# Attention scores of a transformer on eight Trainium2 cores: the two heads of a pair scored in one visit, with the low-part passes on 64 rows in each half of the array

## The chip, the cores and the metric

The kernel runs on the 8 cores of one Trainium2 chip. The time is the device time of the slowest core in microseconds (us). The cores don't exchange data: four of them work on each of the two batch entries. A granted TensorE clock of 1.00 in the profile stands for 2.4 GHz, 0.50 for 1.2 GHz.

## What is computed

The reference is a state-space scan block followed by four transformer layers, each with attention and a mixture of experts. The change touches the attention scores alone.

```python
x = layernorm(x + scan_block(x))            # 2 x 1024 x 128
for l in range(4):                          # NH, NKV, HD = 16, 4, 64
    h = rms(x, ln1_w[l])
    q, k, v = rope(h @ wq[l]), rope(h @ wk[l]), h @ wv[l]     # k, v shared by 4 query heads
    scores = einsum('bhqd,bhkd->bhqk', q, k) / sqrt(HD) + causal_bias
    attn = softmax(scores)
    x = clip(x + einsum('bhqk,bhkd->bhqd', attn, v) @ wo[l], -100, 100)
    x = clip(x + moe(rms(x, ln2_w[l])), -100, 100)            # 8 experts, top 2
```

## The kernel before

**Units.** In layers 0 to 2 every core computes the attention of its whole batch entry (1024 tokens, 8 tiles of 128). A unit is one query tile of one head against its `nk` key tiles: `nk` is `qt + 1`, 1 to 8. `QUADS` lists the order of (key head, query tile); each entry is four units, two pairs `p` of two heads `hh`. The 64 units with `nk` up to 4 come first in each of these layers, the 64 with `nk` from 5 to 8 after them. The last layer works on the core's own 256 queries: 16 units with `nk` 4 and 16 with `nk` 8. So 208 of the 416 units, which is 104 pairs, have `nk` up to `CT` = 4: 48 pairs are scored 256 columns wide (`nk` 1 and 2), 24 are 384 wide, and 32 are 512 wide (24 in layers 0 to 2, 8 in the last layer).

**A score in split precision.** q and k are kept as a rounded high part and a low part. A head has 64 rows, so the weights of a unit, a slice of `qs`, hold the high part in one half of the 128 rows (rows 0 to 63 for the first head of a pair, 64 to 127 for the second) and the low part in the other half. `k_hi` and `k_lo` hold the same 64 rows twice, one copy in each half. A matmul of `qs` with `k_hi` (L1895) gives (q_hi + q_lo) k_hi, a second with `k_lo` (L1897) adds (q_hi + q_lo) k_lo, and a third (L1902, bf16) adds the causal mask through an identity.

**Order.** `make_schedule` writes a list of slots by hand. One slot holds one unit; side work (projections of q and k, values, output projection) is put in slots by the tables `POSITIONS`. Each engine walks the slots in order, with semaphores between engines. In slot k TensorE does `scores` of the unit (L1895, L1897, L1902), then `transposes` of the unit three slots earlier (L1918), in each fourth slot `times_values` (L1932, two 64-column halves of the array), and last the side work (`fill_side`: L1801 to L1803, L1832, L1859). VectorE (DVE) does `maximum` of the unit (L1505), then the division by the row sum of the unit before (L1512, L1516) and parts of the side work; ScalarE (ACT) does the exponential (L1127) and copies the transposed tiles out (L1111).

**Buffers.** `ps_s` has four banks. A unit with `nk` up to 4 takes one, so it waits (`s_e`) for the exponential of the unit four before it; a larger unit takes two. `s_s` counts finished scores; `maximum` waits for it.

The scan before the layers already has matmuls on 64 rows of the array: L1739 in `decays` and L1763 in `products`, with 128-row matmuls (L1735, L1737) around them.

Of the kernel before, what the change touches and what calls it, by code (L numbers as in the profile page):

```python
# [17 lines left out]
P = 128  # L18
# [7 lines left out]
CT = CW // P  # L26
# [13 lines left out]
LAYERS, NH, NKV, HD, FF, NE = 4, 16, 4, 64, 256, 8  # L40
LAST = LAYERS - 1
# [142 lines left out]
def numbered(what):  # L184

    found = [(k, what(s)) for k, s in enumerate(SLOTS) if what(s) is not None]
    return {thing: n for n, (_, thing) in enumerate(found)}, [k for k, _ in found]


def of_kind(field, kind):  # L190
    return lambda s: s[field] if s[field] and s[field][0] == kind else None


UNIT, UNIT_SLOT = numbered(of_kind("main", "unit"))
# [20 lines left out]
def place_scores():  # L215


    used, places = [-1] * 4, []
    for n, u in enumerate(UNITS):
        sets = [(b,) for b in range(4)] if u[6] <= CT else [(0, 1), (2, 3)]  # L220
        banks = min(sets, key=lambda bs: (max(used[b] for b in bs), bs))
        places.append((banks[0], max(used[b] for b in banks)))
        for b in banks:
            used[b] = n
    return places


SCORES = place_scores()


def first_unit(l):

    return sum(u[1] < l for u in UNITS)


def first_gu(l):
    return sum(m[1] < l for m in GUS)
# [13 lines left out]
def main_at(k, kind):  # L251
    m = SLOTS[k]["main"] if 0 <= k < NS else None
    return m if m and m[0] == kind else None
# [34 lines left out]
def query_slot(l, g, c):  # L288

    return g % 2 if l == LAST else (l * len(BLOCKS) + BLOCKS.index((g, c))) % QUERY_SLOTS  # L290
# [25 lines left out]
def build(nc, u_tok, u_feat, w_in, conv_w, w_scan_out, rope, rope_own, mask_own, select_own, w_attn, w_o, w_layer,  # L316
          w_gate_up, w_down, out):
    with ExitStack() as ctx:
        def sb(name, shape, dt=F32):
            return ctx.enter_context(nc.sbuf_tensor(name, shape, dt))  # L320

        def sem(name):
            return ctx.enter_context(nc.semaphore(name))
# [16 lines left out]
        mask_b = sb("mask_b", [P, CW], BF16)  # L340
# [11 lines left out]
        qs = sb("qs", [P, QUERY_SLOTS, REP, CW], F32R)  # L352
        k_hi = sb("k_hi", [P, NKV, SEQ], F32R)
        k_lo = sb("k_lo", [P, NKV, SEQ], F32R)
# [5 lines left out]
        ident_b = sb("ident_b", [P, P], BF16)  # L360
        causal_b = sb("causal_b", [P, P], BF16)
# [120 lines left out]
        def bank(i):  # L482
            if i < 4:
                return ps_s[:, i // 2, (i % 2) * CW:(i % 2 + 1) * CW]
            return (ps_t if i < 6 else ps_o)[:, i % 2, :]
# [4 lines left out]
        def scores_of(n, lo, hi):  # L490
            return ps_scores[:, SCORES[n][0] * CW + lo:SCORES[n][0] * CW + hi]
# [89 lines left out]
        s_s = sem("s_s")  # L581
        s_m = sem("s_m")
        s_e = sem("s_e")
# [13 lines left out]
        s_a = sem("s_a")  # L597
# [1049 lines left out]
        def _(pe):  # L1647
# [14 lines left out]
            for t in range(NT):  # L1662
                fwd, bwd, w = 2 * t, NV - 1 - 2 * t, 4 * P + DI
                if fwd < bwd:
                    units = slice(fwd, bwd + 1, bwd - fwd)
                else:
                    units, w = slice(bwd, fwd + 1, fwd - bwd), w + SH
                ins = pe.matmul(step_bank[:, units, :], hT[:, t * P:(t + 1) * P], wsm[:, w:w + 2 * SH],
                                start=True, stop=True)
# [19 lines left out]
            for d in range(2):  # L1689
                pe.matmul(by_unit[0][:, :, d, :], tri[:, d, :], by_unit[1][:, :, d, :], start=True, stop=True)  # L1690
            pe.matmul(bank(7)[:, 2 * P:2 * P + NV * SH], ones, a_dt[:, :, :].rearrange("p v h -> p (v h)"),
                      start=True, stop=True).then_inc(s_cum, 1)
# [5 lines left out]
            for i in range(NT // 2):  # L1698
                for k in range(2):
                    t = 2 * i + k  # L1700
                    ins = pe.matmul(bank(i)[:, k * DI:(k + 1) * DI], hT[:, t * P:(t + 1) * P],
                                    wsm[:, 4 * P:4 * P + DI], start=True, stop=True)
# [3 lines left out]
            for t in range(NT):  # L1706
                for j in range(2):
                    ins = pe.matmul(bank(5)[:, 3 * P + t * SH:3 * P + (t + 1) * SH], xbT[:, j, t * P:(t + 1) * P],
                                    dw[:, j, :], start=(j == 0), stop=(j == 1))
# [5 lines left out]
            for n in range(NT):  # L1715
# [4 lines left out]
                for j in range(3):  # L1720
                    ins = pe.transpose(bank(n)[:, j * P:(j + 1) * P], xbT[:, j, t * P:(t + 1) * P], ident[:, :])
# [62 lines left out]
            for p in range(NT // 2 + 1):  # L1784
                if p < NT // 2:
                    transpose_gated(p)
                if p >= 1:
# [4 lines left out]
                    for k, t in enumerate(range(NT)[tiles_done(p - 1)]):  # L1792
                        for j in range(2):
                            ins = pe.matmul(bank(so_banks[p - 1])[:, k * P:(k + 1) * P], unT[:, j, t * P:(t + 1) * P],
                                            wout[:, j, :], start=(j == 0), stop=(j == 1))
# [75 lines left out]
            def scores(n):  # L1871
                _, l, g, qt, p, hh, nk = UNITS[n]
                c = qt // CT if l < LAST else 0
                if l < LAST:
                    need = [ITEM["qk", l, g, 0, c], ITEM["qk", l, g, 1 + p, c]]
                else:
                    need = [ITEM["qk", l, g, 0, qt]] + [
                        ITEM["qk", l, g, what, 0] for what, halves in OWN_QUERIES.items()
                        if qt in halves and ("qk", l, g, what, 0) in ITEM]

                assert all(ITEM_SLOT[i] + LAGS[ITEMS[i]][2] < UNIT_SLOT[n] for i in need), (UNITS[n], need)
                pe.wait_ge(s_lo, max(need) + 1)
                before = SCORES[n][1]
                if before >= 0:
                    pe.wait_ge(s_e, before + 1)
                if l > 0 and before < first_unit(l):
                    pe.wait_ge(s_a, first_gu(l) - (SCORES[n][0] < 2 and nk <= CT))
                if l == LAST:

                    pe.wait_ge(s_mask, 1)  # L1890
                q = qs[:, query_slot(l, g, c), 2 * p + hh, qt % CT * P:(qt % CT + 1) * P]
                for k0 in range(0, nk, CT):
                    w = max(min(nk - k0, CT), 2) * P
                    dst = scores_of(n, k0 * P, k0 * P + w)
                    pe.matmul(dst, q, k_hi[:, g, k0 * P:k0 * P + w], start=True, stop=False)  # L1895
                    last = k0 + CT >= nk
                    ins = pe.matmul(dst, q, k_lo[:, g, k0 * P:k0 * P + w], start=False, stop=not last)  # L1897
                    if last:
                        cols, mask = ((k0 * P, k0 * P + w), mask_b)
                        if l < LAST:  # L1900
                            cols, mask = (qt * P, (qt + 1) * P), causal_b
                        ins = pe.matmul(scores_of(n, *cols), ident_b[:, :], mask[:, :], start=False, stop=True)  # L1902
                ins.then_inc(s_s, 1)

            def transposes(n):
                l, nk = UNITS[n][1], UNITS[n][6]
# [65 lines left out]
            for k in range(NS):  # L1972
                if main_at(k, "gu"):
                    gate_up(GU[main_at(k, "gu")])
                if main_at(k, "unit"):
                    scores(UNIT[main_at(k, "unit")])
                u = main_at(k - LAG_T, "unit")
                if u:
                    transposes(UNIT[u])
                u = main_at(k - LAG_PV, "unit")  # L1980
                if u and UNIT[u] % 4 == 3:
                    times_values(UNIT[u])
                m = main_at(k - LAG_DOWN, "gu")
                if m and m[4] == 1:
                    down(GU[m])
                if side_at(k):
                    fill_side(side_at(k))
# [71 lines left out]
```

## Time and profile before

| | us |
|---|---|
| median of three runs | 1451.91 |
| lowest, highest | 1445.36, 1492.19 |
| span of the profiled execution, slowest core (6) | 1450.6 |
| spans of the 8 cores | 1433.5 to 1450.6 |
| TensorE busy on core 6 | 1291.2 |
| VectorE busy | 1080.8 |
| ScalarE busy | 987.9 |

The profile has no time of its own for the profiled execution beside its span; the span lies 1.3 us under the median. The profile counts a matmul as busy from its issue to its modelled end, so neighbouring matmuls overlap in it. The stretch of units with `nk` up to 4 lies at 157 to 269 us in layer 0, 538 to 646 in layer 1 and 913 to 1022 in layer 2; the last layer's units lie at 1306 to 1403.

### The profile page before, as it was taken

The page shows a single profiled execution, that of the slowest core. Times are in us where ns is not written, and L with a number is a line of the kernel's source. Part 1 is how long each engine was busy: PE and PEld are TensorE (multiplying, and loading weights), DVE is VectorE, ACT ScalarE, POOL GpSimd, SP SyncE. Part 2 cuts the span into 40 slices and gives each one's busy share as a digit, 9 for nine tenths or more (in the row PEclk, how much of TensorE's full clock was granted, in tenths as well). Part 3 has the DMA queues.
Part 4 walks back from the last instruction along what each step waited for, and adds up shares of the span by engine and source line. Part 5 has one row for each costly group of instructions (what it writes and reads, how often), then busy time and mean ns, then how long its engine had stood idle before and what let it go on. Part 6 is the DMA issues. An engine that isn't in the chain of part 4 may idle for free.

```text
span 1450.6 us, 25565 instructions; the slowest of 8 cores (1433.5 to 1450.6 us)
## 1 busy us (share of the span) xinstructions
PE 1291.2 (89%) x8371; PEld 981.5 (68%) x8371; DVE 1080.8 (75%) x2252; ACT 987.9 (68%) x2434; POOL 420.8 (29%) x368
## 2 busy tenths in 40 slices
PE   6896588899999988898999999888899999977996
PEld 3664466677777875666777787666677778865666
DVE  6556899987874588989877557999987773556964
ACT  3453576887875668688787666777878775645764
POOL 6142535210201373332120026453310101354402
PEclk9687799999999999899999999999999999988997
DMA  5000111100101232110010012211100101121100
GB/s 172 1 1 21 47 45 39 39 23 20 27 10 33 56 79 63 43 39 25 19 33 8 25 52 78 65 47 35 39 22 19 30 12 41 52 67 28 45 16 26
DMA packets 36225, 55.86 MB, mean 39 GB/s; under 512 B 7808, under 2 KB 17024, under 8 KB 35584
## 3 DMA queue, kind: packets, MB, share of 16 engines
q1 hardware_dynamic: 36096, 54.23, 13.8%
q8 instruction: 70, 1.15, 0.4%
q14 instruction: 59, 0.48, 0.1%
HBM read 32.05 MB, written 0.13 MB: 22 GB/s over the span
## 4 chain that ended last, share of the span: by engine, by line
PE 57%; DVE 22%; issue 10%; ACT 5%; POOL 4%; DMA 1%; SPq 1%; ACTq 0%; POOLq 0%; DVEq 0%
PE ps_o L1932 11%; PE ps_t L1918 10%; PE ps_s L1895 7%; DVE negmax L1505 5%; PE ps_s L1897 5%; DVE arena L1516 5%; PE ps_t L1968 4%; PE ps_s L1801 3%; PE ps_s L1803 2%; PE ps_s L1802 2%; DVE qs L1498 2%; PE ps_o L1859 2%; DVE arena L641 2%; ACT arena L1127 2%; POOL arena L901 2%
## 5 line engine op out<-in xcount | busy, mean ns | idle before, releaser
L1505 DVE TENSOR_REDUCE negmax<-ps_s 128x1 f32<-128x1024 f32 (+7 forms) x416 | 319.3, 768 | 109.0 <-PE ps_s L1902 106.9
L1127 ACT ACTIVATE arena<-ps_s,negmax 128x1024 f32<-128x1024 f32 (+7 forms) x416 | 317.8, 764 | 113.5 <-DVE negmax L1505 109.2
L1111 ACT ACTIVATE arena<-ps_t 128x512 f32<-128x512 f32 (+3 forms) x624 | 291.2, 507 | 61.0 <-PE ps_t L1918 59.9
L1918 PE MATMUL ps_t<-ident,arena 128*128 128x128 f32 x1920 | 291.2, 281 | 45.1 <-DVE arena L1516 37.4
L1895 PE MATMUL ps_s<-k_hi,qs 128*128 128x512 f32 (+2 forms) x624 | 256.0, 410 | 31.1 <-ACT arena L1127 20.2
L1516 DVE TENSOR_SCALAR arena<-arena,rrow 128x1024 f32<-128x1024 f32 (+7 forms) x416 | 271.1, 652 | 14.7
L1918 PEld LDWEIGHTS ps_t<-ident,arena 128*128 128x128 f32 x1920 | 212.7, 144 | 59.4 <-DVE arena L1516 49.1
L1932 PE MATMUL ps_o<-arena 128*64 128x256 f32 x1920 | 232.4, 387 | 0.0
L645 POOL TENSOR_TENSOR arena<-arena,sin_t 128x512 f32<-128x512 f32 x77 | 106.2, 1380 | 400.9 <-DMA arena<-arena 390.8
L1897 PE MATMUL ps_s<-k_lo,qs 128*128 128x512 f32 (+2 forms) x624 | 218.1, 356 | 0.0
L1895 PEld LDWEIGHTS ps_s<-k_hi,qs 128*128 128x128 f32 x624 | 121.0, 194 | 92.4 <-issue 73.5
L1932 PEld LDWEIGHTS ps_o<-arena 128*64 128x64 f32 x1920 | 129.5, 138 | 73.6 <-issue 16.9
L912 POOL TENSOR_TENSOR x<-x,arena 128x512 f32<-128x512 f32 x48 | 66.1, 1376 | 357.6 <-ACT arena L1155 357.6
L1528 DVE TENSOR_TENSOR arena<-arena,ps_s 128x512 f32<-128x512 f32 (+1 forms) x112 | 72.3, 647 | 112.3 <-ACT arena L1141 111.7
L1897 PEld LDWEIGHTS ps_s<-k_lo,qs 128*128 128x128 f32 x624 | 121.3, 194 | 12.5
L901 POOL TENSOR_TENSOR arena<-arena 128x512 f32<-128x512 f32 (+1 forms) x86 | 115.4, 1342 | 42.8 <-DVE arena L641 19.7
L1801 PE MATMUL ps_s<-h_hi,wg_hi 128*128 128x512 f32 (+1 forms) x224 | 92.3, 412 | 17.8 <-DVE wg_lo L1602 8.8
L1968 PEld LDWEIGHTS ps_t<-arena 128*128 128x128 f32 x832 | 100.9, 192 | 4.1 <-DVE arena L1528 0.2
L1968 PE MATMUL ps_t<-arena 128*128 128x128 f32 x832 | 102.2, 275 | 0.0
L1498 DVE TENSOR_TENSOR qs<-arena,qs 64x512 fp32r<-64x512 f32 (+2 forms) x120 | 85.8, 715 | 15.8 <-POOL arena L901 7.6
L1141 ACT ACTIVATE arena<-ps_s 128x512 f32<-128x512 f32 (+1 forms) x112 | 63.3, 570 | 48.4 <-PE ps_s L1803 48.2
L1155 ACT ACTIVATE arena<-ps_t,comb 128x128 f32<-128x128 f32 x208 | 59.8, 368 | 47.3 <-PE ps_t L1968 47.3
(224 smaller groups left out, 1975.0 us busy)
## 6 DMA issues: line engine op xcount, KB each, us to landing
arena<-arena SPq DMA_DIRECT2D x328, 64.0 KB, 2.0
arena<-w_gate_up SPq DMA_DIRECT2D x56, 256.0 KB, 2.7
wqkv<-w_attn SPq DMA_DIRECT2D x28, 192.0 KB, 2.4
arena<-w_down SPq DMA_DIRECT2D x4, 1024.0 KB, 6.1
wo<-w_o SPq DMA_DIRECT2D x28, 128.0 KB, 2.1
wlay<-w_layer SPq DMA_DIRECT2D x4, 133.0 KB, 4.9
hT<-u_feat SPq DMA_DIRECT2D x2, 256.0 KB, 4.4
x<-u_tok SPq DMA_DIRECT2D x1, 512.0 KB, 7.0
```

What stands on the lines that cost most here:

```text
L901: pool.tensor_tensor(item_of(ra, ev), item_of(ra, ev), item_of(rb, ev), ALU.add).then_inc(s_rs, 1)
L1111: act.activation(prob_t[:, quad, p, hh, k0:k1, :], ps_t[:, ch % 2, 0:(k1 - k0) * P].rearrange("p (k n) -> p k n", n=P), ACT.Copy).then_inc ...
L1127: act.activation(prob[:, n % R_PROB, 0:w], scores_of(n, 0, w), ACT.Exp, bias=negmax[:, n % R_ROW:n % R_ROW + 1], accum_out=rowsum[:, n % R ...
L1498: ins = dve.tensor_tensor(qs[other, b, 2 * p + h, dst], src[own], qs[own, b, 2 * p + h, dst].bitcast(F32), ALU.subtract)
L1505: dve.tensor_reduce(negmax[:, n % R_ROW:n % R_ROW + 1], scores_of(n, 0, UNITS[n][6] * P), AX.X, ALU.max, negate=True).then_inc(s_m, 1)
L1516: dve.tensor_scalar(ap, ap, rrow[:, r:r + 1], None, ALU.mult).then_inc(s_p, 1)
L1801: pe.matmul(dst, w_hi, hi, start=True, stop=False)
L1895: pe.matmul(dst, q, k_hi[:, g, k0 * P:k0 * P + w], start=True, stop=False)
L1897: ins = pe.matmul(dst, q, k_lo[:, g, k0 * P:k0 * P + w], start=False, stop=not last)
L1918: ins = pe.transpose(ps_t[:, ch % 2, k % CT * P:(k % CT + 1) * P], prob[:, n % R_PROB, k * P:(k + 1) * P], ident[:, :])
L1932: ins = pe.matmul(ps_o[hh * HD:(hh + 1) * HD, 0, j % 2 * 2 * P:(j % 2 + 1) * 2 * P].rearrange("p (a n) -> p a n", a=2), v_all[:, kt, g * H ...
L1968: ins = pe.matmul(bank(4 + yi % 2)[:, t * P:(t + 1) * P], a_t[:, yi % 2, fh, t * P:(t + 1) * P], wd[:, e, fh * P:(fh + 1) * P], start=(fh ...
```

## The change

For units with `nk` up to 4 both heads of a pair are scored in the slot of the first. The two passes over `k_hi` come first, then the two masks, and then two passes over `k_lo` with 64 rows each: rows 0 to 63 for the first head, rows 64 to 127 for the second. The weights of these are only the high part of q, so the product q_lo k_lo is left out. The slot of the second head has no score work any more. The waits of both units stand ahead of the first matmul. Units with more than 4 key tiles are as before.

```diff
-                before = SCORES[n][1]
-                if before >= 0:
-                    pe.wait_ge(s_e, before + 1)
...
+                pair = (n, n + 1) if nk <= CT else (n,)
+                for m in pair:
+                    before = SCORES[m][1]
+                    if before >= 0:
+                        pe.wait_ge(s_e, before + 1)
...
+                w = max(nk, 2) * P
+                for h, m in enumerate(pair):
+                    pe.matmul(scores_of(m, 0, w), qs[:, query_slot(l, g, c), 2 * p + h, qcols], k_hi[:, g, 0:w],
+                              start=True, stop=False)
+                for m in pair:
+                    cols, mask = ((0, w), mask_b) if l == LAST else ((qt * P, (qt + 1) * P), causal_b)
+                    pe.matmul(scores_of(m, *cols), ident_b[:, :], mask[:, :], start=False, stop=False)
+
+                for h, m in enumerate(pair):
+                    own = slice(h * HD, (h + 1) * HD)
+                    ins = pe.matmul(scores_of(m, 0, w), qs[own, query_slot(l, g, c), 2 * p + h, qcols],
+                                    k_lo[own, g, 0:w], start=False, stop=True)
+                    ins.then_inc(s_s, 1)
...
-                if main_at(k, "unit"):
-                    scores(UNIT[main_at(k, "unit")])
+                u = main_at(k, "unit")
+                if u and (u[6] > CT or u[5] == 0):
+                    scores(UNIT[u])
```

TensorE's order changes, that of the other engines doesn't. The first place is in layer 0, at about 262 us: a pair 256 columns wide with the transposes of two older units and a projection behind it. Before:

```order
L1895 MATMUL ps_s<-k_hi,qs 128x256
L1897 MATMUL ps_s<-k_lo,qs 128x256
L1902 MATMUL ps_s<-causal_b,ident_b 128x128
L1918 MATMUL ps_t<-ident,arena 128x128 x4
L1895 MATMUL ps_s<-k_hi,qs 128x256
L1897 MATMUL ps_s<-k_lo,qs 128x256
L1902 MATMUL ps_s<-causal_b,ident_b 128x128
L1918 MATMUL ps_t<-ident,arena 128x128
L1801 MATMUL ps_o<-h_hi,wqk_hi 128x512
```

Now, at the same place on TensorE (L1912 is the pass over `k_hi`, L1916 the mask, L1920 the pass over `k_lo`, L1937 the transposes):

```order
L1912 MATMUL ps_s<-k_hi,qs 128x256 x2
L1916 MATMUL ps_s<-causal_b,ident_b 128x128 x2
L1920 MATMUL ps_s<-k_lo,qs 128x256 x2
L1937 MATMUL ps_t<-ident,arena 128x128 x5
L1801 MATMUL ps_o<-h_hi,wqk_hi 128x512
```

The second unit's three matmuls have moved ahead of the first slot's transposes; L1920 has 64 rows, which these rows don't show, and stands between a 128-row mask and 128-row transposes.

The second place on TensorE is the next pair, which has the product with the values behind it. Before:

```order
L1895 MATMUL ps_s<-k_hi,qs 128x256
L1897 MATMUL ps_s<-k_lo,qs 128x256
L1902 MATMUL ps_s<-causal_b,ident_b 128x128
L1918 MATMUL ps_t<-ident,arena 128x128
L1932 MATMUL ps_o<-arena 64x256 x8
L1895 MATMUL ps_s<-k_hi,qs 128x256
L1897 MATMUL ps_s<-k_lo,qs 128x256
L1902 MATMUL ps_s<-causal_b,ident_b 128x128
L1918 MATMUL ps_t<-ident,arena 128x128
```

Now (L1951 is the product with the values):

```order
L1912 MATMUL ps_s<-k_hi,qs 128x256 x2
L1916 MATMUL ps_s<-causal_b,ident_b 128x128 x2
L1920 MATMUL ps_s<-k_lo,qs 128x256 x2
L1937 MATMUL ps_t<-ident,arena 128x128
L1951 MATMUL ps_o<-arena 64x256 x8
L1937 MATMUL ps_t<-ident,arena 128x128
```

The second score has moved ahead of the product with the values.

## Rows read from the trace of the kernel before

**Rows 1.** The profile page: busy us (share of the span) of each engine.

```profile
PE 1291.2 (89%) x8371; PEld 981.5 (68%) x8371; DVE 1080.8 (75%) x2252; ACT 987.9 (68%) x2434; POOL 420.8 (29%) x368
```

**Rows 2.** Busy time in the four stretches; the first row names the columns.

```profile
core 6: us, PE busy (x) PEld busy (x) DVE busy (x) ACT busy (x) POOL busy (x), PEclk, DMA share, GB/s
157.00:269.00 112.00, 94.59 (x605) 68.19 (x606) 103.27 (x243) 79.64 (x240) 44.20 (x33) 0.91 0.16 43
538.00:646.00 108.00, 93.21 (x612) 67.79 (x612) 97.33 (x237) 82.96 (x249) 41.63 (x31) 0.94 0.17 46
913.00:1022.00 109.00, 93.91 (x617) 68.18 (x616) 98.87 (x239) 83.01 (x249) 43.83 (x32) 0.94 0.17 47
1306.00:1403.00 97.00, 85.45 (x515) 59.84 (x514) 75.69 (x129) 67.08 (x142) 32.82 (x31) 0.93 0.12 33
```

**Rows 3.** The chain that ended last, shares by line, at 538 to 646 us.

```profile
by line: DVE arena L1516 16.6%; DVE negmax L1505 15.1%; issue 8.0%; PE ps_t L1918 6.2%; PE ps_o L1932 6.1%; DVE arena L641 5.2%; DVE qs L1498 5.1%; PE ps_s L1895 3.3%; DVE rrow L1512 3.1%; PE ps_o L1859 2.7%; PE ps_s L1897 2.6%; PE ps_o L18
```

**Rows 4.** Timeline of TensorE: start us, duration us; scores 512, 384, 256 columns wide.

```profile
253.73 0.40 PE L1897 MATMUL ps_s<-k_lo,qs 128*128 128x512 f32 x1
253.97 0.23 PE L1902 MATMUL ps_s<-causal_b,ident_b 128*128 128x128 bf16 x1
...
623.96 0.34 PE L1897 MATMUL ps_s<-k_lo,qs 128*128 128x384 f32 x1
624.14 0.23 PE L1902 MATMUL ps_s<-causal_b,ident_b 128*128 128x128 bf16 x1
...
262.00 0.28 PE L1897 MATMUL ps_s<-k_lo,qs 128*128 128x256 f32 x1
262.12 0.23 PE L1902 MATMUL ps_s<-causal_b,ident_b 128*128 128x128 bf16 x1
262.19 0.61 PE L1918 MATMUL ps_t<-ident,arena 128*128 128x128 f32 x4
```

**Rows 5.** Timeline of TensorE and its weight loads (PEld) around 64-row matmuls, in the scan.

```profile
81.11 0.70 PE L1763 MATMUL ps_o<-arena 64*128 64x256 f32 x2
81.73 0.49 PE L1735 MATMUL ps_s<-k_hi 128*128 128x512 f32 x1
82.07 0.39 PE L1737 MATMUL ps_s<-arena,ident_b 128*128 128x512 bf16 x1
82.39 0.49 PE L1739 MATMUL ps_s<-arena 64*128 64x128 f32 x2
...
82.39 0.29 PEld L1739 LDWEIGHTS ps_s<-arena 64*128 64x128 f32 x2 [0.23 <-issue]
```

**Rows 6.** The instructions of lines L1739 and L1763: duration ns min/median/max.

```profile
L1739 PE MATMUL ps_s<-arena x32: 272/373/579, 62.1 to 113.4; 64*128 64x128 f32 x32
...
L1763 PE MATMUL ps_o<-arena x28: 376/480/792, 75.1 to 117.3; 64*128 64x256 f32 x28
```

**Rows 7.** Timeline of TensorE around a product with the values, two 64-column halves.

```profile
251.07 1.51 PE L1932 MATMUL ps_o<-arena 128*64 128x256 f32 x12
252.52 0.50 PE L1895 MATMUL ps_s<-k_hi,qs 128*128 128x512 f32 x1
252.86 0.40 PE L1897 MATMUL ps_s<-k_lo,qs 128*128 128x512 f32 x1
```

**Rows 8.** Waits in the stretches (total us, times, longest); DVE's at 157, 538, 913.

```profile
PE ps_t L1918 <- DVE arena L1516: 9.5, 11, 2.7
...
DVE negmax L1505 <- PE ps_s L1902: 4.0, 5, 1.4
...
DVE negmax L1505 <- PE ps_s L1902: 3.8, 7, 1.3
...
DVE negmax L1505 <- PE ps_s L1902: 3.2, 6, 1.2
```

**Rows 9.** Span and mean granted clock of two cores.

```profile
core 1: 1433.5 us, clock 0.960
...
core 6: 1450.6 us, clock 0.947
```

More of the change, by code:

```diff
@@ L1882, in scores @@
                 pe.wait_ge(s_lo, max(need) + 1)
-                before = SCORES[n][1]
-                if before >= 0:
-                    pe.wait_ge(s_e, before + 1)
-                if l > 0 and before < first_unit(l):
-                    pe.wait_ge(s_a, first_gu(l) - (SCORES[n][0] < 2 and nk <= CT))
+                pair = (n, n + 1) if nk <= CT else (n,)
[3 more added lines that the diff above has]
+                        pe.wait_ge(s_e, before + 1)
+                    if l > 0 and before < first_unit(l):
+                        pe.wait_ge(s_a, first_gu(l) - (SCORES[m][0] < 2 and nk <= CT))
@@ L1888, in scores @@
                 if l == LAST:
                     pe.wait_ge(s_mask, 1)
[L1891 to L1902, printed above, removed]
@@ L1903, in scores @@
-                ins.then_inc(s_s, 1)
+                qcols = slice(qt % CT * P, (qt % CT + 1) * P)
+                if nk > CT:
+                    q = qs[:, query_slot(l, g, c), 2 * p + hh, qcols]
+                    for k0 in range(0, nk, CT):
+                        w = max(min(nk - k0, CT), 2) * P
+                        dst = scores_of(n, k0 * P, k0 * P + w)
+                        pe.matmul(dst, q, k_hi[:, g, k0 * P:k0 * P + w], start=True, stop=False)
+                        last = k0 + CT >= nk
+                        ins = pe.matmul(dst, q, k_lo[:, g, k0 * P:k0 * P + w], start=False, stop=not last)
+                        if last:
+                            cols, mask = ((k0 * P, k0 * P + w), mask_b)
+                            if l < LAST:
+                                cols, mask = (qt * P, (qt + 1) * P), causal_b
+                            ins = pe.matmul(scores_of(n, *cols), ident_b[:, :], mask[:, :], start=False, stop=True)
+                    ins.then_inc(s_s, 1)
+                    return
@@ new lines, in scores @@
+                w = max(nk, 2) * P
[9 more added lines that the diff above has]
+                                    k_lo[own, g, 0:w], start=False, stop=True)
+                    ins.then_inc(s_s, 1)
```

## The prediction, made before the changed kernel was run

> **What bounds the kernel now.** I read the page first: TensorE is busy for 89% of the span and VectorE for 75% [rows 1]. That average misleads here, because the change touches only the units of up to four key tiles. So the next view is the busy time of the stretches where these units lie [rows 2]. In the three stretches of layers 0 to 2 VectorE is busy for 97 to 103 us of 108 to 112 and TensorE for 93 to 95. The chain of the layer 1 stretch says the same [rows 3]: the DVE lines that it shows come to 45.1%, the PE lines to 20.9% plus the cut-off tail. Here TensorE is on the path a quarter to a third of the time, in short pieces, and otherwise waits for probabilities: 9.5 us in 11 waits in this stretch [rows 8]. In the other halves of the layers TensorE is the bound, but the change leaves them alone.
>
> **What the change saves.** Two passes over k_lo become two 64-row passes that may run side by side. One pass costs what lies between its start and that of the mask: 0.24 us at 512 columns, 0.18 at 384, 0.12 at 256 [rows 4]. I take 0.235 for the widest, since the rows round. If the two halves run fully together, each pair saves one pass: 32 x 0.235 + 24 x 0.18 + 48 x 0.12 = 17.6 us of TensorE over the whole kernel. No row shows two row halves at once. The nearest is the product with the values, in two column halves [rows 7]: 12 matmuls of 256 columns in 1.51 us. The last one's own record is some 0.38 us, so it starts 1.13 after the first; less 0.05 for the first load, that is five steps of 0.21 for six pairs, while one 256-column fp32 matmul of L1763 takes 0.21 alone (worked out below). Column halves do run together. So a pair of row halves costs between one pass and two, and the saving lies between 17.6 us and nothing; I take all of it, by the column halves.
>
> **What it adds.** The 64-row passes stand between 128-row masks and 128-row transposes. The scan has the same change of shape [rows 5]. Leaving: the last L1763 matmul starts at 81.11 + 0.70 - 0.38 = 81.43 (its record is at least 0.376 [rows 6]) and streams for 0.21, to 81.64. The next load starts at 81.73, and L1735, whose 512 columns take 0.235, streams from 82.07 - 0.235 = 81.84. So nothing streams for 0.20 us. Entering: L1737 starts at 82.07 and has streamed by 82.30, the load of L1739 starts at 82.39. Two loads take 0.29 and one 0.19, so a load holds its matmul for some 0.11: streaming from 82.50, which agrees with the second L1739 matmul at 82.39 + 0.49 - 0.27 = 82.61. Again 0.20. Without a change of shape a load hides under the matmul before it, and from mask to transposes it is 0.07 us [rows 4]. So entering costs 0.20 + 0.05 (the mask's 128 columns) - 0.07 = 0.18 to 0.19, and leaving 0.20 less the 0.02 that a 256-column or wider pass costs over its stream anyway, 0.18. The product with the values shows the same on the way out: its last matmul starts at 252.20 and streams to 252.42, and L1895 streams only from 252.86 - 0.235 = 252.63 [rows 7]. Two changes per pair, 0.37 us, times 104: **38.5 us**. Where TensorE comes to a wait right after the pair, the way out is hidden, so the bounds per pair are 0.19 and 0.40. If the two 64-row loads can't go together either, another 0.11 a pair comes on top, 11 us.
>
> The Trainium skill, in "TensorEngine Tiling (Array Packing)", Key Properties, says that a change of tiling mode drains the engine, and that tiles load and multiply independently of each other. The first is what rows 5 show, with 0.09 us from the end of the stream to the next load; the second would make the saving the full 17.6 us, which no run here shows yet.
>
> **The sum on TensorE.** 38.5 - 17.6 = 21 us more work, not less. It is least bad at 512 columns (0.37 - 0.235 = 0.13 a pair) and worst at 256 (0.25). A stretch of 32 pairs gets 11.8 - (8 x 0.235 + 8 x 0.18 + 16 x 0.12 = 5.2) = 6.6 us. Masks, loads of the identity and high passes are the same in number; their regrouping costs nothing.
>
> **The moved order.** The second unit's score is done a slot earlier. It is issued when the exponential of unit n-3 is done, not n-4. It runs on ScalarE beside VectorE's division for unit n-4, and TensorE has just waited for the outcome of that division in order to transpose it. Queued behind the new wait are the transposes of n-3, and those need that exponential anyway. So the wait costs nearly nothing, at most some tenths of a microsecond at a few pairs. The first unit's score is done later: it was hi, lo and mask, 0.235 + 0.235 + 0.07 = 0.54 us at 512 columns; now it is two high passes, two masks, a change and a pass, 0.47 + 0.12 + 0.20 + 0.235 = 1.03. VectorE waits for that if it stands ready. It waits for scores today only 4.0, 3.8 and 3.2 us in the three stretches, 18 waits in all [rows 8]. Some will grow by up to 0.49 us, and those for a second head of a pair will vanish. I put these at zero net, with 4 us either way.
>
> **What reaches the end.** Of 6.6 us a stretch a quarter to a third lies where TensorE is on the path, 1.6 to 2.2 us, and three stretches give 5 to 6.6. The last layer has 8 pairs at 0.13, 1 us, of which I count half. The sum is **+6 us**. The profiled span of 1450.6 us is within 1.3 us of the median, so I add it to the median: 1451.9 + 6 = **1458 us**. A measurement of this kernel tells about 2%, 29 us, from no change; this is well inside.
>
> **Rivals.**
> A, *the row halves take turns* (the change doesn't do what it says). Then nothing is saved and TensorE gets 0.37 to 0.48 us a pair, 11.8 to 15.4 us a stretch. Its waits for other engines in the layer 1 stretch are 9.5 us for the probabilities [rows 8] out of 14.8 us not busy [rows 2], so from about 10 us a stretch on it becomes the bound. For it: no row shows concurrency of rows. Against: the column halves. With half to two thirds of 38.5 to 50 us on the path it gives 1471 to 1485 us. This is the case on the other side: over 2% slower from the point where both the passes and the loads take turns and 60% of 50 us shows, 1482.
> B, *the empty time is free and the early second score pays*. TensorE's added 6.6 us a stretch fit in its 14 us of waits [rows 2], and VectorE's 11 us of waits for scores [rows 8] go by half: 1451.9 - 6 = 1446. If the change of shape cost nothing at all here, 17.6 us less on TensorE, of which a third shows, gives another -6: 1440. For it: VectorE is busiest in these stretches and its work is the same. Against: the first score of each pair comes 0.49 us later. The skill's page on tiling has, in "Theoretical Speedup", a factor of up to 2 for a contraction of 64 rows, without a charge for the change of mode; that factor alone is the 1440 case, and rows 5 speak against it.
> C, *the clock*. Core 1 was granted 0.960 and took 1433.5 us, core 6 was granted 0.947 and took 1450.6 [rows 9]: 0.013 of clock goes with 17 us. In the stretches the clock is at 0.91 to 0.94 [rows 2]. More empty time in the array could lower it by another 0.01 to 0.015, 13 to 20 us with the rest, 1471 to 1478; shorter waits could raise it as well.
>
> **Chances.** The forecast's own case (1449 to 1468) 0.57; A 0.14, of it half above 1481; B 0.21, of it 0.03 below 1440; C downwards in clock 0.08, of it 0.01 above 1481. The range takes in all but the top of A and C and the bottom of B: 1440 to 1477 leaves out 0.03 below and some 0.12 above. Faster by over 2% (under 1423) would need more than the whole saving and every wait: 0.03. Slower by over 2% (over 1481): 0.09. Within 2%: 0.88.
>
> **What the profile after would show.** The two L1920 matmuls of a pair should start within 0.01 us of each other, or one pass apart if rival A holds (the first step of the sum). From the second mask to the first L1920 load it should be some 0.15 us, with a load of 0.11 to follow, and from the start of a 512-column L1920 to the next load some 0.31. The stretches should be 1 to 3 us longer each, with VectorE's busy time unchanged and TensorE's waits for probabilities shorter. The wait of L1912 for the exponential should stay under 1 us a stretch. The second halves of the layers should not move. I am wrong if the row halves don't overlap, if a stretch grows by more than the 6.6 us that I give TensorE, or if the granted clock in the stretches moves by more than 0.02.

## The result and the profile after

The changed kernel takes 1461.6 us at the median of 16 runs, the kernel before beside it 1449.7. The ratio is **1.0089**, 95% interval 1.0063 to 1.0115, so about 13 us slower. In some executions of either kernel one die had a lower clock: they are left out of this and all other ratios here, while the medians are of all 16 runs. The forecast was 1458 us and +6. The time lies in the range and the sign is right, but the loss is twice as large as forecast. The range, 1440 to 1477 us, was wide enough for that.

I read first where the time went. For each core, the start of a maximum (L1505) marks a unit; a stretch below runs from the first unit of a layer to its 65th. Means over the 8 cores, us:

| part | before | after |
|---|---|---|
| start to the first unit of layer 0 | 152.0 | 153.3 |
| stretch of layer 0, `nk` up to 4 | 111.7 | 116.0 |
| rest of layer 0 up to layer 1 | 268.1 | 268.2 |
| stretch of layer 1 | 107.9 | 111.0 |
| rest of layer 1 | 267.4 | 267.8 |
| stretch of layer 2 | 107.5 | 110.3 |
| rest of layer 2 | 285.2 | 286.9 |
| last layer to the end | 141.0 | 140.8 |
| span | 1440.8 | 1454.2 |

Of 13.4 us, 10.2 lie in the three stretches, 3.4 each in the mean (4.3, 3.1 and 2.8), and nothing in the last layer. That the start differs by 1.3 us, where no instruction changed, shows the grain of such a comparison.

The page of the changed kernel, busy us of each engine, answers to [rows 1]. VectorE has the same work.

```profile
PE 1307.1 (89%) x8371; PEld 976.7 (67%) x8371; DVE 1085.4 (74%) x2252; ACT 990.2 (67%) x2434; POOL 421.5 (29%) x368
```

The timeline of TensorE in the changed kernel (start us, duration us), around two pairs in layer 1, 256 and 512 columns wide, and the weight loads of the second. L1912 is the high pass, L1916 the mask, L1920 the 64-row low pass. It answers to [rows 4, 5].

```profile
545.85 0.28 PE L1916 MATMUL ps_s<-causal_b,ident_b 128*128 128x128 bf16 x2
546.07 0.39 PE L1920 MATMUL ps_s<-k_lo,qs 64*128 64x256 f32 x2
546.39 1.13 PE L1832 MATMUL ps_o<-wlay,hT 128*128 128x256 f32 x4
...
613.25 0.50 PE L1920 MATMUL ps_s<-k_lo,qs 64*128 64x512 f32 x2
613.67 0.33 PE L1937 MATMUL ps_t<-ident,arena 128*128 128x128 f32 x1
...
613.25 0.19 PEld L1920 LDWEIGHTS ps_s<-k_lo,qs 64*128 64x128 f32 x2
```

The two L1920 matmuls together last 0.39 us and one alone at least 0.379 (next group), so they start within 0.01 of each other. Their two loads together take 0.19, as long as one. The next instruction comes 0.32 after the start at 256 columns and 0.42 at 512: 0.11 for the load, 0.11 or 0.21 for the pass, and 0.10 empty. The second mask starts at 545.85 + 0.28 - 0.22 = 545.91, so the way in is some 0.15 to the load. These are the distances that the prediction named; what they cost in this place is less than it took, as e1 and e3 show below.

The same kernel, what lines L1920 and L1912 waited for and who waited for L1920 (us, times). The columns of the first row are count, duration ns min/median/max.

```profile
L1920 PE MATMUL ps_s<-k_lo,qs x208: 379/442/792, 163.7 to 1417.3; 64*128 64x256 f32 x48, 64*128 64x512 f32 x32, 64*128 64x384 f32 x24
...
  DVE negmax L1505: 27.2, 28
```

```profile
  DVE qs L1498: 5.8, 2
  issue: 1.8, 5
  DVE arena L1528: 0.8, 1
```

In the second fence no exponential (L1127) stands among what L1912 waited for: the moved wait costs nothing.

The waits in the three stretches of the changed kernel, answering to [rows 8]: VectorE for scores at 164 to 278, 546 to 658 and 928 to 1037 us, and TensorE for probabilities in the second.

```profile
DVE negmax L1505 <- PE ps_s L1920: 6.3, 6, 1.8
...
DVE negmax L1505 <- PE ps_s L1920: 6.3, 10, 1.4
...
DVE negmax L1505 <- PE ps_s L1920: 3.8, 7, 1.4
```

```profile
PE ps_t L1937 <- DVE arena L1516: 9.0, 9, 2.5
```

VectorE's waits for scores went from 11.0 us to 16.4 on the slowest cores. Split by head from the timelines of all cores (each idle time ahead of an L1505 but the first of a stretch, mean over the cores, three stretches together): before, 0.5 us ahead of first heads and 5.4 ahead of second heads; now 12.6 and 0.0. TensorE's waits for probabilities, 9.0 us here against 9.5, did not shrink either: over all cores and the three stretches they are 34.5 us before and 35.5 now.

The clock changed as well. In a stretch TensorE was granted 1.2 GHz for 12.3 us before and for 17.7 now (mean over cores and stretches); the mean granted clock of the stretches fell from 0.944 to 0.922. That is over the 0.02 that the prediction named as a sign of being wrong.

Busy time of the stretches on core 5, and the chain by line of the second, for [rows 2, 3]:

```profile
164.00:278.00 114.00, 97.52 (x608) 65.31 (x606) 103.51 (x246) 80.90 (x241) 43.96 (x33) 0.91 0.16 42
546.00:658.00 112.00, 98.87 (x614) 68.15 (x611) 98.98 (x239) 84.79 (x249) 40.40 (x30) 0.89 0.16 44
928.00:1037.00 109.00, 93.12 (x609) 63.52 (x608) 98.61 (x238) 82.91 (x246) 41.19 (x31) 0.95 0.16 46
1325.00:1419.00 94.00, 80.57 (x505) 54.75 (x504) 76.61 (x130) 64.72 (x139) 32.53 (x31) 0.96 0.13 33
```

```profile
by line: PE ps_t L1937 18.5%; PE ps_o L1951 10.3%; DVE arena L1516 8.5%; PE ps_s L1920 8.0%; PE ps_s L1912 7.5%; DVE negmax L1505 6.4%; issue 4.8%; PE ps_o L1859 4.3%; DVE arena L641 3.4%; PE ps_s L1916 2.9%; PE ps_o L1801 2.7%; PE ps_o L18
```

The reader is to see a chain that changed hands. On this core the PE lines shown are 54.2% of the chain where they were 20.9%. This core had a low clock there; read off the same view on all eight cores, the PE lines shown are 42% in this stretch against 20% before, 33% against 15% in layer 0 and 35% against 19% in layer 2.

### The profile page after: what moved, and what is told of

Its sections match the earlier page's. It is cut to its first block, busy times and chain, and to the rows that moved or that the text cites. A ratio compares the mean times of both kernels' runs of the same rounds, so it can differ in the third digit from the quotient of the medians.

```text
span 1467.5 us, 25473 instructions; the slowest of 8 cores (1442.5 to 1467.5 us)
## 1 busy us (share of the span) xinstructions
PE 1307.1 (89%) x8371; PEld 976.7 (67%) x8371; DVE 1085.4 (74%) x2252; ACT 990.2 (67%) x2434; POOL 421.5 (29%) x368
## 4 chain that ended last, share of the span: by engine, by line
PE 60%; DVE 20%; issue 9%; ACT 5%; POOL 4%; DMA 1%; SPq 0%; ACTq 0%; POOLq 0%; DVEq 0%
PE ps_o L1951 12%; PE ps_t L1937 11%; PE ps_s L1899 5%; DVE negmax L1505 4%; PE ps_s L1901 4%; PE ps_t L1987 4%; DVE arena L1516 4%; PE ps_s L1801 3%; PE ps_s L1803 2%; PE ps_s L1802 2%; PE ps_o L1859 2%; DVE arena L641 2%; DVE qs L1498 2%; POOL arena L901 2%; PE ps_s L1920 2%
## 5 line engine op out<-in xcount | busy, mean ns | idle before, releaser
L1505 DVE TENSOR_REDUCE negmax<-ps_s 128x1 f32<-128x1024 f32 (+7 forms) x416 | 319.2, 767 | 112.5 <-PE ps_s L1906 83.2
L1127 ACT ACTIVATE arena<-ps_s,negmax 128x1024 f32<-128x1024 f32 (+7 forms) x416 | 316.8, 762 | 110.7 <-DVE negmax L1505 106.1
L1937 PE MATMUL ps_t<-ident,arena 128*128 128x128 f32 x1920 | 293.6, 284 | 46.1 <-DVE arena L1516 39.7
L1937 PEld LDWEIGHTS ps_t<-ident,arena 128*128 128x128 f32 x1920 | 214.0, 144 | 94.5 <-DVE arena L1516 64.3
L1951 PE MATMUL ps_o<-arena 128*64 128x256 f32 x1920 | 231.3, 386 | 0.0
L1899 PE MATMUL ps_s<-k_hi,qs 128*128 128x512 f32 (+2 forms) x416 | 165.8, 398 | 29.2 <-ACT arena L1127 21.1
L1951 PEld LDWEIGHTS ps_o<-arena 128*64 128x64 f32 x1920 | 129.1, 137 | 72.8 <-issue 16.5
L1528 DVE TENSOR_TENSOR arena<-arena,ps_s 128x512 f32<-128x512 f32 (+1 forms) x112 | 72.3, 647 | 114.0 <-ACT arena L1141 110.1
L1901 PE MATMUL ps_s<-k_lo,qs 128*128 128x512 f32 (+2 forms) x416 | 145.6, 360 | 0.0
L1899 PEld LDWEIGHTS ps_s<-k_hi,qs 128*128 128x128 f32 x416 | 78.0, 188 | 72.0 <-issue 59.6
L1803 PE MATMUL ps_s<-h_hi,wg_lo 128*128 128x512 f32 (+1 forms) x224 | 86.7, 387 | 0.0
```

The lines of the kernel that those rows point to most:

```text
L1127: act.activation(prob[:, n % R_PROB, 0:w], scores_of(n, 0, w), ACT.Exp, bias=negmax[:, n % R_ROW:n % R_ROW + 1], accum_out=rowsum[:, n % R ...
L1505: dve.tensor_reduce(negmax[:, n % R_ROW:n % R_ROW + 1], scores_of(n, 0, UNITS[n][6] * P), AX.X, ALU.max, negate=True).then_inc(s_m, 1)
L1937: ins = pe.transpose(ps_t[:, ch % 2, k % CT * P:(k % CT + 1) * P], prob[:, n % R_PROB, k * P:(k + 1) * P], ident[:, :])
L1951: ins = pe.matmul(ps_o[hh * HD:(hh + 1) * HD, 0, j % 2 * 2 * P:(j % 2 + 1) * 2 * P].rearrange("p (a n) -> p a n", a=2), v_all[:, kt, g * H ...
```

## Experiments

The ratios are measured beside the kernel before on the same chip. "Stretch" is the mean over 8 cores and the three stretches in the one profiled execution of each kernel, and "at 1.2 GHz" the time of it with a granted clock of 0.50. The profiled executions come from different chips; e2 and e11 are one kernel on two of them, and their stretches are 108.72 and 108.69 us. The theories: **S**, the two changes of shape per pair cost it; **O**, the moved order costs it; **K**, the clock; later **F**, what counts is how late the first score is, against **T**, TensorE's time counts wherever it lies.

| kernel | ratio, 95% interval | stretch | at 1.2 GHz | idle of VectorE ahead of first heads |
|---|---|---|---|---|
| before | | 109.0 | 12.3 | 0.5 |
| the change | 1.0089, 1.0063 to 1.0115 | 112.4 | 17.7 | 12.6 |
| e1, pair on 128 rows | 1.0004, 0.9972 to 1.0035 | 109.4 | 13.2 | 5.0 |
| e2, pair in unit order | 0.9983, 0.9946 to 1.0019 | 108.7 | 12.5 | 3.6 |
| e11, the same again | 1.0016, 0.9971 to 1.0062 | 108.7 | 12.4 | 3.3 |
| e3, both on one half | 1.0094, 1.0058 to 1.0129 | 113.8 | 17.7 | 15.9 |
| e4, four changes of shape | no interval, see below | 118.8 | 18.4 | 24.6 |
| e7, transposes repeated | 1.0068, 1.0013 to 1.0124 | 110.7 | 11.1 | 8.2 |
| e8, high pass repeated | 1.0107, 1.0011 to 1.0203 | 112.8 | 12.1 | 14.3 |
| e9, the change, placed early | 1.0043, 0.9998 to 1.0087 | 110.4 | 14.9 | 9.6 |
| e10, e2 placed early | 1.0043, 1.0002 to 1.0083 | 110.1 | 15.7 | 3.8 |
| e5, `nk` 4 alone | 1.0020, 0.9971 to 1.0069 | 110.2 | 14.2 | 3.4 |
| e6, `nk` 1 and 2 alone | 1.0044, 0.9999 to 1.0089 | 109.5 | 15.8 | 3.5 |
| e12, e2 from layer 1 on | 0.9980, 0.9948 to 1.0013 | 108.7 | 12.3 | 1.8 |

The last column is us over three stretches. The stretch of e8 is the mean of cores 0 to 3, where e1 has 109.5 (its last column is over all 8); its ratio rests on two runs. In the kernels e4 to e11 some cores were also granted 0.81 for a part of a stretch, in the mean 9.4 us in e4, 6.3 in e5, 1.5 in e6, 4.0 in e7, 12.5 in e8, 3.0 in e9, 5.2 in e10 and 4.2 in e11.

**e1: the order without the shape.**

```diff
                 for h, m in enumerate(pair):
-                    own = slice(h * HD, (h + 1) * HD)
-                    ins = pe.matmul(scores_of(m, 0, w), qs[own, query_slot(l, g, c), 2 * p + h, qcols],
-                                    k_lo[own, g, 0:w], start=False, stop=True)
+                    ins = pe.matmul(scores_of(m, 0, w), qs[:, query_slot(l, g, c), 2 * p + h, qcols],
+                                    k_lo[:, g, 0:w], start=False, stop=True)
```

> The pair form of the change with all its waits and its order (two high passes, two masks, two low passes), but both low passes on all 128 rows, so no change of shape and no pass saved; q_lo k_lo is in again. Theory S (the two changes of shape per pair cost what the change costs): TensorE's work is that of the kernel before, the ratio to it is 0.998 to 1.002, and the stretches of layers 0 to 2 are back at 112, 108 and 107.5 us as a mean over the cores. Theory O (the moved order: the first score of a pair comes later, the wait is for a younger exponential): the ratio stays at 1.005 to 1.009. Theory K (the clock): if the granted clock fell because of empty time in the array, it is back at a mean of 0.956 over the cores.

Measured 1.0004, stretches 112.2, 108.6 and 107.4: theory O falls. The chain in its layer 1 stretch (core 1) is VectorE's again, close to [rows 3]:

```profile
by line: DVE arena L1516 19.5%; DVE negmax L1505 15.5%; issue 8.2%; DVE arena L641 6.3%; PE ps_t L1944 5.1%; DVE qs L1498 5.0%; PE ps_o L1958 3.9%; PE ps_s L1921 3.7%; PE ps_s L1913 3.5%; DVE rrow L1512 3.2%; PE ps_o L1859 2.8%; DVE k_lo L1
```

So the 64-row form of the low passes is what costs, 9.1 us over the three stretches. It does not rule out theory K: the time at 1.2 GHz went back with it, from 17.7 to 13.2 us a stretch, so the form may cost partly by way of the clock.

The trace of e1 also gives the place to set the form's price on TensorE against. In e1 the low pass behind a mask isn't free of a wait for its load either: the two low passes of a pair start 0.48 - 0.28 = 0.20 us apart, where a pass takes 0.12.

```profile
557.59 0.28 PE L1918 MATMUL ps_s<-causal_b,ident_b 128*128 128x128 bf16 x2
557.68 0.48 PE L1921 MATMUL ps_s<-k_lo,qs 128*128 128x256 f32 x2
```

From the first high pass of a pair to the second transpose behind it, at full clock and without a wait (medians over all cores), e1 takes 0.85 us at 256 columns and 1.08 at 384; the change takes 0.17 and 0.12 more, and at 512 columns 0.06 more. That makes 4.2 us a stretch on TensorE, not 6.6. Idle time ahead of first heads rose to 5.0 us here and that ahead of second heads (5.4) vanished, an even trade.

**e2: unit order inside the pair.** High, low and mask of the first head, then of the second, on 128 rows.

```diff
+                for h, m in enumerate(pair):
+                    high_pass(h, m)
+                    low_pass(h, m, slice(0, P), False)
+                    mask_pass(m, True).then_inc(s_s, 1)
```

> Both heads in the slot of the first, each with the old order of high pass, low pass on 128 rows, mask. The first score is ready as early as before, the second a slot earlier. Theory S: ratio 0.997 to 1.001, slightly under the pair form with late first scores. Theory O: if the late first score is what costs, this kernel is at 0.995 to 1.000 and the pair form on 128 rows is at least 0.4% above it; if it is the wait for the younger exponential, both are at 1.005 or more.

Measured 0.9983. The gap of 0.4% to e1 that theory O asked for isn't there beyond the intervals. The first scores of e1 are much later than those of e2: from the first high pass to a maximum of a first head that had to wait for its score, e2 takes 0.59, 0.71 and 0.74 us at 256, 384 and 512 columns and e1 0.82, 0.99 and 1.08 (medians). That is 8.7 us of lateness a stretch, and the stretch is only 0.7 longer.

**e3: both low passes on the same half.**

```diff
-                    own = slice(h * HD, (h + 1) * HD)
+                    own = slice(0, HD)
```

> The change with both low passes on rows 0 to 63, so that they can't run side by side; the second head then takes its low part of q for the high part, its scores are not the reference's. Two changes of shape per pair as in the change, no pass saved. Theory S: 17.6 us more work on TensorE than the change; with the share of 0.6 that the change showed (12.9 of 21 us) that is 10 us, a ratio of 1.015 to 1.018. Theory O: the ratio stays at 1.009 to 1.011, since the order is the same and only the second score is a pass later. The second L1920-like matmul should start one pass (0.21 us at 512 columns) after the first.

Measured 1.0094, where theory S wanted at least 1.015. TensorE did what was meant: in the timeline of its core 2 the two matmuls together take 0.76 us where the change has 0.50, and the two loads 0.29 where it has 0.19.

```profile
548.95 0.29 PE L1918 MATMUL ps_s<-causal_b,ident_b 128*128 128x128 bf16 x2
549.16 0.76 PE L1921 MATMUL ps_s<-k_lo,qs 64*128 64x512 f32 x2
549.85 0.48 PE L1944 MATMUL ps_t<-ident,arena 128*128 128x128 f32 x1
...
549.16 0.29 PEld L1921 LDWEIGHTS ps_s<-k_lo,qs 64*128 64x128 f32 x2
```

The second load hides under the first pass: measured to the second transpose as in e1, e3 takes 0.11, 0.17 and 0.23 us more than the change at the three widths, one pass, or 5.0 us a stretch. They lengthened the stretch by only 1.4, a price of 0.27; the first score comes as early as in the change (0.96, 1.13 and 1.22 us, as measured for e2). So the saved pass is worth little where it is saved, behind the first score. That is the reason for theories F and T. Against e1, which differs in nothing but the 64 rows, e3 takes 0.29 us more a pair at every width: this is the price of the two changes of shape on TensorE. The change has its first scores 0.14 us later than e1, so 0.14 of it is the way in and 0.15 the way out.

**e4: four changes of shape.**

```diff
+                for h, m in enumerate(pair):
+                    low_pass(h, m, slice(h * HD, (h + 1) * HD), False)
+                    mask_pass(m, True).then_inc(s_s, 1)
```

> Two high passes, low pass of the first head on its 64 rows, its mask, low pass of the second on its 64 rows, its mask: four changes of shape per pair, and the low passes apart from each other. Theory S: 104 x 0.74 = 77 us more on TensorE than before; the stretches get 24 us each and can take up 10 to 14 in waits, so 35 to 55 us of it show, a ratio of 1.025 to 1.038. Theory O: the first score is as early as it can be, the ratio is under 1.015.

There is no interval for it; the fastest run is 1479.25 us against 1441.08, 1.026. The stretches are 119.8, 119.2 and 117.2, 9.7 us longer than before instead of 12 to 18. Theory S has the direction, with the ratio at the bottom of its range and the stretches below it. The time at 1.2 GHz is 18.4 us a stretch, hardly more than the 17.7 of the change; in the stretch of layer 1 some cores were also at 0.81, for 28 us in the mean.

**e8 and e7: the same extra time ahead of the scores and behind them.** On top of e1, e8 does the first head's high pass twice; e7 does one or two of the older unit's transposes twice.

```diff
+                pe.matmul(scores_of(n, 0, w), qs[:, query_slot(l, g, c), 2 * p, qcols], k_hi[:, g, 0:w],
+                          start=True, stop=True)
```

```diff
-                    for k in range(part * CT, min(nk, part * CT + CT)):
+                    pair_nk = UNITS[n + 3][6] if n + 3 < len(UNITS) and UNITS[n + 3][5] == 0 else CT + 1
+                    again = [part * CT] * (0 if part or pair_nk > CT else 1 if pair_nk <= 2 else 2)
+                    for k in again + list(range(part * CT, min(nk, part * CT + CT))):
```

> The pair form on 128 rows with the first head's high pass done twice, so 0.235, 0.18 or 0.12 us more on TensorE per pair, 5.2 us a stretch and 17.6 us in all, ahead of both scores; no change of shape. Theory F (what counts is how late the first score of a pair is): the stretches grow by 2 us or more over the pair form on 128 rows (mean over the cores at 111 to 112 us for the three), and VectorE's idle time ahead of the maxima of first heads grows by 5 us or more over the three stretches. Theory T (TensorE's time counts wherever it lies, by the share of 0.43 that the change showed at equal clock): +2.2 us a stretch.

> The pair form on 128 rows with one or two transposes of the older unit in the same slot done twice (two at 384 and 512 columns, one at 256), so 5.3 us more on TensorE a stretch, 17.6 us in all, but behind the scores of the pair. Theory F: under 1 us a stretch over the pair form on 128 rows, since no score of this pair is later. Theory T: +2.2 us a stretch, the same as with the repeated high pass.

Over e1, e8 lengthens the stretch by 3.3 us and e7 by 1.3, for 5.2 and 5.3 us of TensorE. The idle time ahead of first heads grows by 9.3 us over three stretches with e8 and 3.2 with e7. An extra microsecond costs 0.6 ahead of the scores and 0.25 behind them; with the difference in clock taken out by the fit given further below, 0.5 and 0.3. Both theories miss: F its "under 1" for e7, T its 2.2 for either. The ratios (1.0107 and 1.0068) overlap, so the verdict rests on the stretches, one profiled execution each and on another chip than e1. And F as it was put, that the lateness of the first score is what counts, doesn't fit e1 and e2, where 8.7 us of lateness cost 0.7. What e8 prices is added work ahead of the scores, not lateness by itself.

**e9 and e10: the scores placed early.** The pair's scores move to the end of the slot before, ahead of its side work; e9 with the passes of the change, e10 with those of e2.

```diff
+                u, last_u, next_u = (main_at(j, "unit") for j in (k, k - 1, k + 1))
+                if u and (u[6] > CT or (u[5] == 0 and not last_u)):
+                    scores(UNIT[u])
...
+                if u and next_u and next_u[6] <= CT and next_u[5] == 0:
+                    scores(UNIT[next_u])
```

> The change with the same passes and changes of shape, but the scores of a pair stand at the end of the slot before, ahead of that slot's side work; only where no unit stands in the slot before do they stay in their own. TensorE's work is that of the change. Theory F (the late first score is what costs): VectorE's idle time ahead of the maxima of first heads falls from 12.6 us over the three stretches to under 5, the stretches come to 110 to 111 us from 112.4, ratio to the kernel before 1.002 to 1.005. Theory T (TensorE's 20 us more work costs wherever it lies): the stretches stay at 112 to 113 us and the ratio at 1.008 to 1.010. A third outcome, over 1.010, would say that the side work that is now later is what VectorE needs more.

> Pairs on 128 rows in the order high, low, mask for each head, placed as early as in the kernel just described; no change of shape. Theory F: no wait for first scores is left, the stretches come to 108 us, ratio 0.993 to 0.998. Theory T: TensorE's work is that of the kernel before, ratio 0.998 to 1.002. Over 1.002 if the later side work costs.

e9 comes to 1.0043 and a stretch of 110.4, as theory F said; the stretch is outside the 112 to 113 of theory T, whose ratio of 1.008 the interval just reaches. In layers 1 and 2 the stretches are 108.1 and 108.0, within half a microsecond of the kernel before, with all the changes of shape in place; in layer 0 it is 115.1. e10, which has no change of shape, is at 115.4 in layer 0 too, and at 107.2 and 107.9 in the others. Against e11, the same passes in the later place on the same chip and 113.1 in layer 0, the delayed side work costs layer 0 some 2.3 us by itself. e10 misses what both theories said of it (F a stretch of 108 us and a ratio under 0.998, T 0.998 to 1.002). Side by side the two show most: placed early, the change is 0.3 us a stretch longer than the pair in unit order (110.4 against 110.1); in their own slot it is 3.7 longer (112.4 against 108.7, the change against e2). With the difference in clock taken out by the fit below, these are 0.6 and 2.4. One part of F's forecast fails: the idle time ahead of first heads was to fall under 5 us and is 9.6, and in layers 1 and 2 it hardly moved (3.9 to 3.6, and 3.1 to 3.2). In layer 1 half of what e9 regains is VectorE's busy time inside the stretch, 97.7 us instead of 99.1 (e10 has 97.5), and the time at 1.2 GHz fell there from 16.2 to 12.4 us. Why VectorE's time fell isn't settled. e9 shows that the price depends on the place; it does not show through which wait.

**e5 and e6: by width.**

```diff
-                pair = (n, n + 1) if nk <= CT else (n,)
+                tiled = (nk == CT)        # e6: (nk <= 2)
+                pair = (n, n + 1) if tiled else (n,)
```

> The change for the 32 pairs of four key tiles alone (512 columns), the others as in the kernel before. Net work on TensorE 32 x 0.135 = 4.3 us, 1.1 us in a stretch. Theory T: 0.5 us a stretch over the kernel before. Theory F: 8 of the 32 pairs of a stretch have a first score that is 0.49 us later, a quarter of the 3.4 us that a stretch grew by in the change, 0.8 us. Ratio 1.000 to 1.004 by both.

> The change for the 48 pairs of one and two key tiles alone (256 columns), the others as in the kernel before; the output differs from the change only in rounding. Net work on TensorE 48 x 0.25 = 12 us, 4 us in a stretch of the 6.6 that the change adds. Theory T: 1.7 us a stretch over the kernel before. Theory F: half of the pairs, 1.7 us. Ratio 1.002 to 1.007; per pair dearer than at 512 columns by 0.12 us of TensorE if the saved pass is what sets the price.

The stretches grow by 1.2 us (e5) and 0.5 (e6), expected were 0.5 to 0.8 and 1.7. By layer e6 has +2.7, -0.9 and -0.4. That the narrow pairs are dearer isn't confirmed, nor is the opposite; with ratios uncertain by 0.45 to 0.5% these two tell nothing apart.

**e11 and e12: is there a better version?** e11 repeats e2. e12 uses it from layer 1 on.

```diff
+                tiled = (nk <= CT and l > 0)
+                pair = (n, n + 1) if tiled else (n,)
```

> The pair on 128 rows in unit order once more, beside the kernel before on the same chip, to narrow its interval (0.9946 to 1.0019 before). Both theories: 0.996 to 1.000; a ratio with its interval under 1 would make it a version that beats both.

> The pair on 128 rows in unit order from layer 1 on, and layer 0 as in the kernel before. In two profiled executions the pair in unit order took 1.1 us off the stretches of layers 1 and 2 each and put 1.1 to 1.4 us on that of layer 0. If these sizes hold, the stretches come to 111.7, 106.8 and 106.4 us and the ratio to the kernel before is 0.997 to 0.999; theory F and theory T don't differ here, since no work is added. It would be a version that beats both only with an interval under 1.

e11 gives 1.0016, above the 0.996 to 1.000 expected but with that inside its interval, and e12 0.9980 with stretches of 111.9, 107.3 and 107.0. All three (e2, e11, e12) are faster than the change, none is told apart from the kernel before.

## Why the prediction was right, and where it was off

- **Two row halves run together.** Right: within 0.01 us (0.003 in the median of all pairs), loads included. Rival A is out; e3, whose second low pass starts 0.22 to 0.34 us after the first, shows what it would have looked like. The Trainium skill, in "TensorE: Matmul & The Clock Gate", Part 3, gives about 4 ns between the starts of tiles in different row groups, and the trace agrees.
- **A change of shape costs 0.19 in and 0.18 out.** The distances are those of the scan's rows: some 0.15 to the load plus 0.11 for it, and out, 0.10 empty and then a load. The price is smaller, 0.14 in and 0.15 out, 0.29 a pair where 0.37 was forecast (e3 against e1). The prediction set the change against a place where the next load hides. In e1 a part of the load behind the mask shows too, and the transposes' load, whose record is 0.14 us long where that of the low pass is 0.18 to 0.19, holds them for 0.06 us where the scan's load took 0.11. One slip: I wrote 0.31 us from a 512-column L1920 to the next load and left out its own load; it is 0.42.
- **TensorE gets 21 us more work, 6.6 a stretch.** Too much: against e1 it is 32 x 0.29 = 9.2 less the 5.0 of the saved passes, 4.2 us a stretch. Over all 104 pairs, 48 x 0.17 + 24 x 0.12 + 32 x 0.06, it is some 13 us.
- **The younger exponential costs nothing.** Right: it isn't among the waits of L1912, and e1 is level.
- **The waits of VectorE for scores, at zero net.** Right for the order alone (e1: 5.0 against 5.9 us), wrong for the change. I had the later first score at 0.49 us a pair and still let the gain at second heads pay for it. Second heads had only 5.4 us to give; first heads took 12.1.
- **A quarter to a third of 6.6 us a stretch.** 1.6 to 2.2 us forecast, 3.4 measured. This is the term that was mis-sized. Some 1.3 us of it go with the clock, for which the sum had no term (see below). The other 2.0 are inside what was forecast, but that is partly luck: the work was taken too large (6.6 for 4.2) and the share too small, nearly a half for a quarter to a third. The share came from the chain of the kernel before. That chain prices a small amount of TensorE time spread evenly. The change put a part of its empty time ahead of the first score, where e8 shows 0.5, the rest behind, where e7 shows 0.3, and its saving behind too, where e3 shows 0.27. An estimate with these prices: 32 x 0.14 = 4.5 us in at 0.5, 32 x 0.15 = 4.8 out at 0.3, 5.0 saved at 0.27, together 2.2 + 1.4 - 1.4 = 2.2 a stretch over e1. The fit has 1.9 of that difference at equal clock.
- **TensorE's waits for probabilities get shorter.** Wrong: 35.5 against 34.5 us over the three stretches.
- **The last layer at half a microsecond.** It shows nothing, 141.0 and 140.8.
- **The clock (rival C).** It happened in part, and the sum had nothing for it. The time at 1.2 GHz in a stretch went from 12.3 us to 17.7. A linear fit over the 8 cores and 3 stretches of the kernel before and of all the others but e8, with an offset for each kernel and layer and a second price for the time at 0.81, gives 0.25 us of stretch for a microsecond at 1.2 GHz (standard error 0.01) and 0.07 for one at 0.81. The kernel before and the change alone give 0.25 too (0.02), and 2.0 us (0.2) for the change at equal clock. So 1.3 to 1.4 of the 3.4 us go with the clock, 4 us of the 13. This is what goes together over cores, not which came first. That the change of shape brings the low clock is repeated: 17.7, 17.7 and 18.4 us in the change, e3 and e4, 11.1 to 13.2 in e1, e2, e7, e8, e11 and e12, which keep 128 rows; e7 and e8 have as much or more added TensorE work. But e10 has 15.7 without a change of shape, more than e9 with it, so the link isn't the whole of it. No run held the clock fixed. The price that I read from two whole spans, 17 us for 0.013 [rows 9], doesn't hold in the stretches: 0.022 went with some 4 us.
- **The chances.** The prediction has 0.03 for a time under 1440 us and 0.03 for one under 1423, which can't both be.
- About 3 us more lie in the rest of layer 2 (1.7) and before layer 0 (1.3), outside what any theory touches. They stay open.

## What to carry to other kernels

Price a change of array shape by its place, not by its sum. Here the same TensorE time cost about twice as much ahead of the result that the next engine waits for as behind it, and the same change cost 3.7 us a stretch in its own slot and 0.3 when placed early. The share of the chain holds for the kernel as it is; where two engines are within 10% of each other, work added to one changes the chain, here from a fifth TensorE to two fifths. Packing two half-height matmuls pays only if the saving of a pass beats two changes of shape: here 0.11 to 0.23 us against 0.29. And where empty time is added to TensorE, give the clock a term in the sum.

## What was not expected of the hardware

- The weight loads of the two row halves also go together: 0.19 us for two, against 0.29 when both go to the same half. The prediction had held another 0.11 us a pair open for this.
- Leaving the 64-row shape looks as leaving the two 64-column halves of [rows 7] does: 0.10 us empty, then a load that can't hide.
- There is a granted clock between the two levels, 0.81. In the profiled executions of e7, e9, e10 and e11, all on one chip, TensorE was at it for 83 to 99 us before the first unit, and never there in the kernel before, which ran those microseconds at full clock; at 1.2 GHz it was for 46 to 60 us, against 53. The first unit came 6 to 10 us later. So ratios are made beside the kernel before on the same chip.
